# The scores of an attention's last key tile, taken for two heads at once in every second step

## The diff under test

Key tile 3 of an even step is not computed in that step. In the odd step after it, the tile's scores of both heads come from products of 256 columns (same key tile as weights, the last 128 columns of t of both heads as the moving operand), with one shift product of 256 columns. So t is kept in four buffers, the diagonal tiles of key tile 3 move to `last_diag` (four of them), and the pair's scores lie in the third bank of `ps_sT`, ahead of those of key tile 2. The shift product of key tile 1, which covered key tile 3 too (512 columns), now covers 384. ScalarE takes three exponentials in a step instead of two; Pool masks with two instructions in an even step and three in an odd one, instead of two.

```diff
-TB = 3
+TB = 4
...
-        diag = [sb(f"diag{p}", [P, JT + 1, P], f32r, early) for p in range(2)]
+        diag = [sb(f"diag{p}", [P, JT, P], f32r, early) for p in range(2)]
+        last_diag = sb("last_diag", [P, 4, P], f32r, early)
...
-        sT = ps_sT[:].rearrange("p a n -> p (a n)")[:, 0:SC]
+        sT = ps_sT[:].rearrange("p a n -> p (a n)")
+        pair_at, m2_at = 2 * N, 2 * N + 2 * P
...
-                for at in (0, 7 * P):
-                    stride = 4 * P if at == 0 else P
-                    view = p32[:, g % NP, at:at + 2 * stride].rearrange("p (a n) -> p a n", a=2)[:, :, 0:P]
+                mine, before_it = p32[:, g % NP, :], p32[:, (g - 1) % NP, :]
+                if g % 2 == 0:
+                    views = [mine[:, 0:8 * P].rearrange("p (a n) -> p a n", a=2)[:, :, 0:P], mine[:, 8 * P:9 * P].unsqueeze(1)]
+                else:
+                    views = [mine[:, 0:8 * P].rearrange("p (a n) -> p a n", a=2)[:, :, 0:P], mine[:, 7 * P:9 * P].rearrange("p (a n) -> p a n", a=2),
+                             before_it[:, 7 * P:8 * P].unsqueeze(1)]
+                for view in views:
                     ins = pool.affine_select(out=view, in_=view, compare_op=ALU.is_ge, fill=0.0, base=0,
-                                             pattern=[[0, 2], [1, P]], channel_multiplier=-1)
+                                             pattern=[[0, view.shape[1]], [1, P]], channel_multiplier=-1)
...
-                pool.tensor_tensor(diag[q][:, JT, :], ident[:], shift[:, q, JT - 1:JT].to_broadcast([P, P]), ALU.mult).then_inc(s_diag, 1)
+                pool.tensor_tensor(last_diag[:, g % 4, :], ident[:], shift[:, q, JT - 1:JT].to_broadcast([P, P]), ALU.mult).then_inc(s_diag, 1)
...
-                act.activation(p32[:, g % NP, 0:N], sT[:, 0:N], ACT.Exp, bias=p_bias[:], scale=float(D) ** -0.5).then_inc(s_exp0, 1)
-                act.activation(p32[:, g % NP, N:SC], sT[:, N:SC], ACT.Exp, bias=p_bias[:], scale=float(D) ** -0.5).then_inc(s_exp, 1)
+                def part(out, scores):
+                    return act.activation(out, scores, ACT.Exp, bias=p_bias[:], scale=float(D) ** -0.5)
+
+                mine, before_it = p32[:, g % NP, :], p32[:, (g - 1) % NP, :]
+                part(mine[:, 0:N], sT[:, 0:N]).then_inc(s_exp0, 1)
+                if g % 2 == 0:
+                    part(mine[:, N:N + 3 * P], sT[:, N:N + 3 * P])
+                    part(mine[:, 8 * P:SC], sT[:, m2_at:3 * N]).then_inc(s_exp, 1)
+                else:
+                    upper = sT[:, 2 * P:12 * P].rearrange("p (a n) -> p a n", a=2)[:, :, 2 * P:5 * P]
+                    part(mine[:, N:SC].rearrange("p (a n) -> p a n", a=2), upper)
+                    part(before_it[:, 7 * P:8 * P], sT[:, pair_at:pair_at + P]).then_inc(s_exp, 1)
...
-                for key_tiles in ((0,), (1, 3), (2,)):
-                    if 1 in key_tiles:
+                keys = [[w[:, b * N + m * P:b * N + (m + 1) * P] for w in xt] for m in range(JT)]
+                for m in range(JT - 1):
+                    n = (JT - m) * P
+                    at = m2_at if m == 2 else m * N
+                    if m == 1:
                         wait(pe, s_exp, g)
-                    for m in key_tiles:
-                        n = (JT - m) * P
-                        q0 = m * P
-                        three(sT[:, T_AT[m]:T_AT[m] + n], [w[:, b * N + q0:b * N + q0 + P] for w in xt],
-                              [w[:, g % TB, q0:N] for w in t_s], start=(m == key_tiles[0]), stop=False)
-                    if 0 in key_tiles:
+                    three(sT[:, at:at + n], keys[m], [w[:, g % TB, m * P:N] for w in t_s], stop=False)
+                    if m == 0:
                         pe.wait_ge(s_diag, g + 1)
-                    m = key_tiles[0]
-                    n = sum(JT - m for m in key_tiles) * P
-                    ins = pe.matmul(sT[:, T_AT[m]:T_AT[m] + n], onesr[:], tiles[:, m * P:m * P + n], start=False, stop=True)
+                    if m == 2 and g % 2 == 1:
+                        pair = sT[:, pair_at:pair_at + 2 * P]
+                        three(pair.rearrange("p (a n) -> p a n", a=2), keys[3], [w[:, (g - 1) % TB:(g - 1) % TB + 2, 3 * P:N] for w in t_s],
+                              start=False, stop=False)
+                        pe.matmul(pair, onesr[:], last_diag[:, (g - 1) % 4:(g - 1) % 4 + 2, :].rearrange("p a n -> p (a n)"), start=False, stop=False)
+                    ins = pe.matmul(sT[:, at:at + n], onesr[:], tiles[:, m * P:N], start=False, stop=True)
```

More of the change, by code:

```diff
@@ L26 @@
 VC = H * DH + H
-V_ALL_AT = 2 * TB * N + 2 * (JT + 1) * P + 4 * JT + 4 * JT + 3 * N // 2 + N + 8 * JT + H + NT * H + 2 * VC
+V_ALL_AT = 2 * TB * N + 2 * JT * P + 4 * P + 4 * JT + 4 * JT + 3 * N // 2 + N + 8 * JT + H + NT * H + 2 * VC
 SLOTS = 128 * 152
@@ L494, in spread_shift @@
                 wait(pool, s_sT, g - 1)
-                pool.tensor_tensor(diag[q][:, 0:JT, :], ident_b, shift[:, q, :].unsqueeze(2).to_broadcast([P, JT, P]), ALU.mult)
-                pool.tensor_tensor(diag[q][:, JT, :], ident[:], shift[:, q, JT - 1:JT].to_broadcast([P, P]), ALU.mult).then_inc(s_diag, 1)
+                pool.tensor_tensor(diag[q][:], ident_b, shift[:, q, :].unsqueeze(2).to_broadcast([P, JT, P]), ALU.mult)
+                pool.tensor_tensor(last_diag[:, g % 4, :], ident[:], shift[:, q, JT - 1:JT].to_broadcast([P, P]), ALU.mult).then_inc(s_diag, 1)
             def both_rstd(b):
```

## What the kernel has to compute

```python
y = einsum('bnd,hde->bhne', x, Wkqv) + bkqv      # x: 4 x 512 x 128, 16 heads
k, q, v = y[..., :128], y[..., 128:256], y[..., 256:]   # v: 8 wide
A = einsum('bhnd,bhmd->bhnm', q, k) / sqrt(128)
A = softmax(where(tril(ones((512, 512))), A, -inf))
sa = einsum('bhnm,bhmd->bnhd', A, v).reshape(4, 512, 128)
x = layernorm(x + sa @ Wp + bp)
x = layernorm(x + moe(x))    # router, top 2 of 8 experts, hidden width 512, GELU
```

## Where the time went without the edit

| what | value |
|---|---|
| time, median of 3 runs | 471.49 us (471.32 to 472.07) |
| profiled execution, its own time | 471.28 us |
| span of its trace | 469.3 us |
| TensorE products (PE) busy | 417.6 us, 89% |
| VectorE / ScalarE / Pool busy | 64% / 48% / 59% |
| TensorE in 160 to 220 us from the span's start | busy 20.00 of each 20.00 us |
| ScalarE idle ahead of L625, until TensorE's scores | 107.5 us over 64 steps |
| Pool: masks L478, 128 of them | 50.8 us busy, 421 ns each |

### Profiler output for the unedited kernel

How to read it: one execution, slowest core, us unless ns; L and a number is a source line. 1 busy time by engine, 2 the same in 40 slices (tenths; PEclk the granted TensorE clock), 3 DMA queues, 4 the chain that set the end, 5 groups by cost and what they waited for, 6 DMA issues and landing times.

```text
span 469.3 us, 9380 instructions
## 1 busy us (share of the span) xinstructions
PE 417.6 (89%) x2814; PEld 336.9 (72%) x2814; DVE 299.6 (64%) x1056; ACT 224.5 (48%) x402; POOL 275.1 (59%) x540
## 2 busy tenths in 40 slices
PE   4899998989999899999999999998998999999400
PEld 3687877768787687887777878767676677777300
DVE  7785768667677655756986557794588444444163
ACT  2364544646365554464454446553454454444214
POOL 4199467574774777676579757478137743333322
PEclk9999999999999999999999999999999999999855
DMA  8900444474900000000000130102201231100052
GB/s 271 312 1 1 160 163 167 155 276 135 243 3 0 14 13 18 7 1 1 1 18 16 59 92 1 47 13 73 59 18 47 86 82 47 45 24 24 28 180 88
DMA packets 30591, 35.10 MB, mean 75 GB/s; under 512 B 3008, under 2 KB 20704, under 8 KB 30544
## 3 DMA queue, kind: packets, MB, share of 16 engines
q1 hardware_dynamic: 26640, 27.73, 18.8%
q0 software_dynamic: 2272, 4.69, 2.8%
q10 hardware_dynamic: 1632, 2.10, 1.4%
HBM read 18.64 MB, written 15.87 MB: 74 GB/s over the span
## 4 chain that ended last, share of the span: by engine, by line
PE 69%; DVE 11%; issue 7%; POOL 6%; DMA 3%; ACT 2%; DVEq 1%; POOLq 0%; SPq 0%; ACTq 0%
PE ps_sT L1360 7%; PE ps_o L1183 7%; PE ps_sT L1170 7%; PE ps_sT L1130 6%; PE ps_sT L1131 6%; PE ps_sT L1129 6%; PE ps_rows L1145 6%; PE ps_t L1129 3%; PE ps_t L1131 2%; PE ps_t L1130 2%; PE ps_rows L1129 2%; PE ps_rows L1131 2%; PE ps_t L1296 2%; PE ps_rows L1130 2%; DVE row_scratch L781 2%
## 5 line engine op out<-in xcount | busy, mean ns | idle before, releaser
L781 DVE CUSTOM_DVE_ANT_0 row_scratch<-ps_rows,causal_row 128x256 bf16<-128x256 f32 (+3 forms) x256 | 110.2, 486 | 54.9 <-PE ps_rows L1145 54.5
L625 ACT ACTIVATE p<-ps_sT,p_bias 128x512 f32<-128x512 f32 x64 | 44.0, 687 | 107.5 <-PE ps_sT L1170 107.4
L478 POOL TENSOR_SCALAR_AFFINE_SELECT p<-p 128x256 f32<-128x256 f32 x128 | 50.8, 421 | 55.3 <-ACT p L626 55.0
L1130 PE MATMUL ps_sT<-t_lo,xt_hi 128*128 128x512 f32 (+3 forms) x256 | 82.4, 322 | 0.0
L1131 PE MATMUL ps_sT<-t_hi,xt_lo 128*128 128x512 f32 (+3 forms) x256 | 82.3, 322 | 0.0
L1129 PE MATMUL ps_sT<-t_hi,xt_hi 128*128 128x512 f32 (+3 forms) x256 | 81.4, 318 | 0.3 <-ACT p L625 0.2
L1170 PE MATMUL ps_sT<-diag,onesr 128*128 128x512 f32 (+1 forms) x192 | 72.1, 375 | 3.6 <-POOL diag L496 3.6
L541 POOL DMA_INDIRECT expert_rows<-y_s,z_in x39 | 37.5, 960 | 60.4 <-ACT y_s L678 58.2
L495 POOL TENSOR_TENSOR diag<-ident,shift 128x512 fp32r<-128x512 f32 x64 | 67.1, 1048 | 5.0
L772 DVE SCALAR_TENSOR_TENSOR t_lo<-ps_t,t_bias,t_hi 128x512 fp32r<-128x512 f32 x64 | 47.8, 747 | 31.0 <-ACT t_hi L619 31.0
L619 ACT ACTIVATE t_hi<-ps_t,t_bias 128x512 fp32r<-128x512 f32 x64 | 44.0, 688 | 38.5 <-PE ps_t L1131 38.4
(11 more groups left out here) (248 smaller groups left out, 719.2 us busy)
## 6 DMA issues: line engine op xcount, KB each, us to landing
slots<-z_lo SPq DMA_DIRECT2D x8, 1040.0 KB
z_in<-slots SPq DMA_DIRECT2D x39, 65.0 KB, 1.9
w_raw<-in_w1T SPq DMA_DIRECT2D x8, 256.0 KB, 2.8
w_rows<-in_w SPq DMA_DIRECT2D x8, 256.0 KB, 3.0
w_s<-in_w2T SPq DMA_DIRECT2D x8, 256.0 KB, 5.4
b_b<-hidden_biases SPq DMA_DIRECT2D x4, 512.0 KB, 3.8
slots<-z_hi SPq DMA_DIRECT2D x8, 195.0 KB
wkT<-in_wkT SPq DMA_DIRECT2D x4, 258.0 KB, 6.6
```

The costliest lines, as they stand in the source:

```text
L478: ins = pool.affine_select(out=view, in_=view, compare_op=ALU.is_ge, fill=0.0, base=0, pattern=[[0, 2], [1, P]], channel_multiplier=-1)
L781: ins = dve.tensor_tensor_reduce(row_scratch[:, bk, at:at + n], ps_rows[:, bk, at:at + n], causal_row[:, N - n:N], 1.0, 2 * MASKED, ALU.ad ...
L1130: pe.matmul(dst, lhs[0], rhs[1], start=False, stop=False)
```

## Timing with the edit

New time over old: 0.9895, so faster.

The changed kernel takes 466.06 us (median of four runs, 465.97 to 468.82) against 471.78 us before (four runs): 5.7 us less, a ratio of 0.9895 (95% interval 0.9872 to 0.9917). It is faster, as forecast, but the time lies just above the range of 460.5 to 466 us, and the gain is two thirds of the 8.7 us that were forecast. The profiled execution took 466.10 us; its span is 464.4 us, 4.9 us less than before.

A forecast was written before the change was run, and what follows sets the result against it. TensorE was taken to bound the attention stage: 9.6 us of its own time saved, less 0.9 us lost where Pool sets the pace, gives 8.7 us and 462.8 us, between 460.5 and 466.

The forecast's parts named there:

- TensorE's own time: Attention products, read start to start: 0.39 us less per step, 0.48 us more in odd ones; 32 pairs gain 9.6 us.
- lost to Pool in the last steps: Four steps with two sends each: Pool's masks, 5.16 us apart, lose about 0.6 us; odd steps' third mask adds some 0.3.
- The forecast's slower side: Pair's products, operand 512 columns apart, don't overlap: 20 us more in all, about 483 us; chance of slower 0.05.
- Elsewhere the extra mask and the extra exponential lie in slack: Outside the four two-send steps, Pool's mask and ScalarE's exponential, an estimated 0.2 us each, cost nothing.
- the waits inside the scores: Attention scores: TensorE waited 3.6 us for Pool's diagonals and 0.2 us otherwise, so its own time counts.
- ScalarE's 107.5 us of idle time: ScalarE sat idle 107.5 us ahead of its exponentials, taken as slack for the extra exponential of an estimated 0.2 us.

## Afterwards

### Why the prediction was right in direction and too high in size

Forecast were 8.7 us of gain, 9.6 us of TensorE's own time less 0.9 us lost to Pool in the last steps; the medians show 5.7 us. In the two profiled executions the account is this: 10.0 us of TensorE's own gain, less 3.2 us in eleven even steps, less 1.2 us by a fall of the clock in step 0 of the changed kernel's execution, plus 0.5 us of an earlier start, less 1.3 us at the end. That is 4.8 us, and the spans differ by 4.9. The fall of the clock is no part of the change, as far as the runs show (see the last section).

**TensorE's own gain was right.** The prediction said that a pair of steps loses 0.39 us in each and pays 0.48 us for the pair's products, 0.30 us net, 9.6 us in all. The interval of a step, from the first product of its scores to that of the next step's, shrank by 0.39 us in free even steps and grew by 0.08 in odd ones (3.83 to 3.45 and 3.82 to 3.90 us in steps 30 and 31), which makes 10.0 us over the attention. The reason given holds too: products of 128 columns behind one another started 0.11 us apart and those of 256 columns 0.12, so that four more of the latter took 0.48 us where two sets of three of the former (0.28 us each) had been, and two shift products of 512 columns (0.28 us each) became two of 384 (0.175). By the Trainium skill, page "TensorE: Matmul & The Clock Gate", section "LDWEIGHTS (loading the stationary operand)", a weight load takes its columns divided by 1.2 in ns, for 128 columns an estimated 107 ns. The trace agrees: short products started 0.11 us apart.

**The pair's strided operand cost nothing.** The forecast's slower side, 483 us if these products did not overlap, did not come: the eight products of 256 columns in the odd step started 0.12 us apart, those with the operand from two places like the others.

**The step that failed: TensorE's own time was taken to be all that counts outside the last steps ("Elsewhere the extra mask and the extra exponential lie in slack"), so that the loss there was put at nothing.** The main cause of the smaller gain is that in nine even steps, where the saving was, TensorE waits for VectorE (and in part for Pool), and these steps gave almost nothing. They lack 3.0 us, about what separates the forecast from the medians. Nine even intervals (steps 8, 10, 16, 18, 26, 34, 42, 50, 58) gave 0.2 us at most, most of them 0.0 to 0.1, instead of 0.39; two others lack 0.2 us together.

In steps 26, 42 and 58, 0.9 us of the loss, the wait stood in the kernel before already: 1.17 us each for VectorE's row maxima ahead of a group of transposes, 3.5 us in all. The prediction counted only the waits inside the scores (3.6 and 0.2 us) and left these out. After the change they took 1.47, 1.46 and 1.49 us: 0.3 of the 0.39 us saved went into them.

In steps 18, 34 and 50, 1.1 us of the loss, the wait is new and the path is read whole: the odd step's exponentials on ScalarE, the high part of t on ScalarE, the low part on VectorE, the division on VectorE, the row scores that need the bank that the division frees. In the kernel before, the division ended at 188.71 us and TensorE's weight load for the row scores began at 188.89: a slack of 0.18 us. The change asks for that bank 0.38 us sooner, while the three exponentials of the odd step take 1.74 us instead of 1.49. The prediction took "TensorE waited for nothing here" for "there is room here", and it took ScalarE's 107.5 us of idle time for slack, though that idle time was spent waiting for TensorE's scores, at the head of this same chain.

For these three steps the cause is shown by runs: with the division moved ahead of the low part of t in VectorE's queue, and nothing of its work changed, these three intervals went from 4.25, 4.24 and 4.24 to 3.93, 3.89 and 3.88 us in the changed kernel, and stayed at 4.26 or 4.27 in the kernel before. The same edit also made the gates of the routing and Pool's sends later, but step 18 lies ahead of the first of either. With the whole edit the change was worth 7.4 us by the medians (469.03 to 461.63 us), 1.4%, instead of 5.7 us, 1.05%; that difference is within the uncertainty of the times. A lighter VectorE did not do it: with all row maxima cut to 128 columns the three intervals of the changed kernel stayed at 4.24 to 4.26 us (4.26 and 4.27 in the kernel before with the same cut). VectorE then stood idle for 0.82 us ahead of the low part of t, and for 0.6 us of them the division behind it had its input; what it waited for was the high part of t, which the longer exponentials hold back by 0.25 us. By the Trainium skill, page "TensorE: Matmul & The Clock Gate", section "Architectural detail: the array is 16× 32×32, not 1× 128×128", the queues of ScalarE and VectorE are strict FIFO. The trace agrees: VectorE did not take the division while it waited those 0.82 us.

**The extra instructions cost nothing by themselves.** With the three exponentials and the extra masks put into the kernel before, TensorE's work unchanged, the time was 471.91 us against 471.84, ratio 1.0000 (0.9988 to 1.0013). The extra instructions cost 0.14 us a step on ScalarE (1.62 to 1.64 us for three exponentials against 1.49 for two), where 0.2 was forecast. So the forecast holds for the old pace of TensorE; at the new pace the chain through the exponentials is the one that the row scores of steps 18, 34 and 50 waited for.

**The end was foreseen, and a little too small.** In the last steps Pool sets the pace with two sends per step (its masks started 5.16 us apart before and 5.26 on average after). Forecast was a loss of 0.9 us; scores 63 started 6.2 us earlier and the span ended 4.9 us earlier, a loss of 1.3 (scores 63 are those of the last step). TensorE's wait for Pool's diagonals there grew from 0.58 to 1.53 us. With four of the sends moved behind the attention the loss was 0.5 us.

**What stays open.** In steps 26, 42 and 58 the change gave 0.1 us, and none with the gates of the routing moved one step later, though the intervals themselves fell to 4.37 us with and without it. With short row maxima added they took 4.23 us, and TensorE's own work is 3.81 us (step 38, which has as many transposes or small products). The chain through t and the dependent slot operations is read from the trace; that it is the cause was not tried by moving it. Steps 8, 10 and 16, 1.0 us of the loss, fall in the time in which weights are prepared. Their waits grew by 0.6 us together: for Pool's diagonals from nothing to 0.21 us in step 8 and from 1.45 to 1.66 in step 16, for VectorE's row maxima from nothing to 0.16 in step 10. No run tested them.

### What to carry to other kernels

When the bounding engine is to be made faster, list all of its waits, for a wait that stands takes up what is saved ahead of it (here 1.17 us became 1.47). Then look how long before its use each release came: one that came 0.18 us early is a wait as soon as 0.39 us are saved. A gain made in every second step is lost where just those steps carry the side work. And before a helper engine is given less to do, see whether its queue holds ready work behind an operation that waits: in three steps moving one division up gave some 0.35 us each, and cutting the row maxima gave nothing.

### What the runs showed that was not expected

- The granted clock of TensorE fell to the lower of its two levels, 1.2 GHz, for some 3 us in step 0: products of 512 columns started 0.43 us apart instead of 0.23. It did so in the profiled executions of the changed kernel (0.57 of full speed in 21 to 25 us), of the kernel with only the side work (0.57) and of the kernel before with the division, the gates and the sends moved, here called reordered (0.66 in that stretch), and not in those of the kernel before, of the kernels with short maxima and of the reordered changed one. It cost 1.1 to 1.6 us of step 0, but much less of the whole: in the reordered changed kernel, which had no such fall, TensorE ran into Pool in step 3 (interval 4.47 us instead of 3.95), and its scores 4 began at 38.35 us, 0.3 us ahead of the changed kernel with the fall (38.66). The fall may be the rule for the kernel before too: its profiled execution had a mean granted clock of 0.972, but of 28 other executions run beside the experiments 25 had 0.969 or 0.970, and an estimated 0.003 is what 3 us at 0.57 take off the mean. That would be why the medians lie 5.7 us apart and the two spans only 4.9; no trace of such an execution was kept.
- The row maxima cut to 128 columns made the kernel before 5.8 us faster (466.01 us), where the waits for them had promised 3.5 us. Its first scores came 1.8 us earlier (20.80 against 22.60 us), and steps 26, 42 and 58 lost 0.9 us together.
- A third instruction costs ScalarE little in a stream, 0.14 us on average of an odd and an even step: the exponentials of an even step took 1.52 us with 128 columns fewer and those of an odd step 1.74 us with 128 more, against 1.49 us for two instructions.
